# The last two graph layers in one block of 64 graphs, and each block's first rows made in the block before

**Trace summary.** How to read it: one execution, slowest core, us unless ns; L and a number is a source line. 1 busy time by engine, 2 the same in 40 slices (tenths; PEclk the granted TensorE clock), 3 DMA queues, 4 the chain that set the end, 5 groups by cost and what they waited for, 6 DMA issues and landing times. The chain is left out here.

```text
span 3158.4 us, 75330 instructions
## 1 busy us (share of the span) xinstructions
PE 3036.0 (96%) x24768; PEld 2804.0 (89%) x24768; DVE 2406.2 (76%) x8049; ACT 1985.8 (63%) x5779; POOL 2002.5 (63%) x2271
## 2 busy tenths in 40 slices
PE   7999997899999999799999999979999997999998
PEld 7999997788888887688888888869999997999997
DVE  5888887688888887677777777757777775777776
ACT  3444443789889888788888888844444443333332
POOL 4777776344344343577777777747777775666666
PEclk9999999999999999899999999989999998999999
DMA  3222222677777776556555556541222212222222
GB/s 111 92 93 93 92 93 89 210 249 250 252 253 247 253 251 234 189 200 205 205 202 206 196 202 210 190 132 61 68 68 68 68 61 71 92 92 92 92 93 80
DMA packets 303410, 474.28 MB, mean 150 GB/s; under 512 B 24496, under 2 KB 196784, under 8 KB 303024
## 3 DMA queue, kind: packets, MB, share of 16 engines
q1 hardware_dynamic: 303024, 469.47, 44.2%
HBM read 168.17 MB, written 75.50 MB: 77 GB/s over the span
## 5 line engine op out<-in xcount | busy, mean ns | idle before, releaser
L1162 ACT ACTIVATE l_probs<-l_neg_scores,l_neg_max 128x256 f32<-128x256 f32 x1536 | 766.9, 505 | 11.1 <-DVE l_neg_max L1339 6.6
L1339 DVE CUSTOM_DVE_ANT_0 l_neg_scores<-l_s_ps,l_sbias 128x256 f32<-128x256 f32 x1536 | 568.8, 419 | 138.3 <-PE l_s_ps L1541 138.2
L1553 PEld LDWEIGHTS l_m_ps<-l_ident_r,l_probs_r 128*128 128x128 f32 x3072 | 298.7, 141 | 52.4 <-issue 37.9
L1349 DVE COPY l_probs_t<-l_m_ps 128x512 f32<-128x512 f32 x448 | 301.7, 685 | 55.6 <-PE l_m_ps L1553 51.2
L1553 PE MATMUL l_m_ps<-l_ident_r,l_probs_r 128*128 128x128 f32 x3072 | 331.7, 246 | 5.7 <-DMA l_probs_r<-l_probs 5.5
L1035 POOL TENSOR_TENSOR l_fold<-l_neg_scores 128x1024 f32<-128x1024 f32 x96 | 228.0, 2375 | 168.1 <-DVE l_neg_max L1339 163.5
L1162 ACT ACTIVATION_READ_ACCUMULATOR l_probs<-l_neg_scores,l_neg_max 128x1 f32 x1536 | 296.7, 193 | 0.0
L1517 PE MATMUL l_m_ps<-l_ht_hi,l_w_hi 128*128 128x256 f32 x1152 | 225.0, 304 | 2.8 <-DVE l_ht_lo L1315 2.8
L1541 PE MATMUL l_s_ps<-l_qk 32*128 32x256 f32 x3072 | 220.9, 401 | 0.9 <-DVE l_neg_max L1339 0.8
L1541 PEld LDWEIGHTS l_s_ps<-l_qk 32*128 32x128 f32 x3072 | 139.4, 184 | 82.6 <-issue 77.9
L1570 PE MATMUL l_m_ps<-l_probs_t,l_v 128*32 128x256 f32 x3072 | 205.8, 385 | 5.2 <-DVE l_probs_t L1349 2.9
(11 more groups left out here) (276 smaller groups left out, 9073.3 us busy)
## 6 DMA issues: line engine op xcount, KB each, us to landing
l_probs_r<-l_probs SPq DMA_DIRECT2D x768, 256.0 KB, 2.8
graph_adj<-in_adj SPq DMA_DIRECT2D x160, 256.0 KB, 4.3
x<-graph_out SPq DMA_DIRECT2D x96, 384.0 KB, 3.4
graph_x<-x SPq DMA_DIRECT2D x96, 384.0 KB, 4.0
l_h_r<-graph_h SPq DMA_DIRECT2D x62, 384.0 KB, 3.0
graph_x<-in_x SPq DMA_DIRECT2D x32, 384.0 KB, 4.4
l_res<-in_x SPq DMA_DIRECT2D x32, 384.0 KB, 3.8
l_res<-x SPq DMA_DIRECT2D x32, 384.0 KB, 4.5
```

The costliest lines, as they stand in the source:

```text
L1162: nc.scalar.activation(probs[u % 2][:, n, t], neg_scores[u % 2][:, n, t], ACT.Exp, bias=neg_max[b % 2][:, head, t:t + 1], scale=-1.0, accu ...
L1339: nc.vector.tensor_tensor_reduce(neg_scores[u % 2][:, n, t], s_ps[n][:, t], sbias[b % 2][:, t], -scale, LARGE, ALU.add, ALU.min, neg_max[b ...
L1349: nc.vector.tensor_copy(probs_t[u % 2][:, n].rearrange("p k n -> p (k n)"), bank[:]).then_inc(freed, 1)
L1553: done = nc.tensor.transpose(bank[:, at:at + P].bitcast(F32R), probs_r[u % 2][:, n, t, k * P:(k + 1) * P], ident_r[:])
```

**Old kernel.**

| what | before |
|---|---|
| time, median of 3 | 3163.13 us (3161.14 to 3163.28) |
| time of the profiled execution | 3160.16 us |
| its span | 3158.4 us |
| TensorE matmul busy | 3036.0 us (96%) |
| VectorE busy | 2406.2 us (76%) |
| GpSimd busy | 2002.5 us (63%) |
| ScalarE busy | 1985.8 us (63%) |
| mean granted TensorE clock | 0.983 of full |

**Reference program.**

```python
def layer0(x, adj):                    # h = relu(layernorm(x)) ahead of each of layers 0 to 3
    u = h @ h.T / sqrt(384); p = softmax(u); delta = p * adj
    attn = delta / (sum(delta, rows) + 1e-10)
    ctx = upper(attn) @ (h @ W_left.T + b_left) + diag(attn) * (h @ W_self.T + b_self) \
        + lower(attn) @ (h @ W_right.T + b_right)
    return relu(layernorm(ctx) * gamma + beta)
...
h = relu(layernorm(x)); x = x + layer0(h, adj)           # L0
h = relu(layernorm(x)); x = x + masked_attention(h, adj)  # L1, 12 heads
h = relu(layernorm(x)); x = x + attention(h, bias=adj)    # L2, 12 heads and an output projection
h = relu(layernorm(x))
for n in range(2):                                        # L3: two layers of the form of L0 (3a, 3b)
    h = layer0(h, adj)  # with the weights of n, no layernorm ahead of the second
x = x + h
return x
```

**Change tried.**

- Layers 3a and 3b become one call of `digcn_stage` with 64 graphs: one set of constants and semaphores, both layers' weights resident, the second layer's split after graphs 1 to 3. The residual has two buffers.
- The first rows of a block are loaded, normalised and put into `h_sb` by the block before it, in its last graphs (for the first block, at its head, ahead of the weight splits and without the wait for the bias vectors).
- In `digcn_stage` the scores of the first graph no longer wait for its weight splits; each projection waits for its own matrix.
- The last graph of a `digcn_stage` is scaled, shifted and finished on VectorE, half by half, into a buffer of its own.

```diff
+    def make_power(self, pool, layer):
+        if layer == len(self.sources):
+            return
+        n = self.head(layer)
+        pool.wait_ge(self.head_stats, 3 * n)
+        wait(pool, self.head_ready, 2 * (n - 1))
+        pool.tensor_scalar(self.var[:], self.mv[:, :, 1], LN_EPS_PRE, None, ALU.add).then_inc(self.head_pow, 1)
+        pool.tensor_scalar(self.neg_mean[:], self.mv[:, :, 0], -1.0, None, ALU.mult).then_inc(self.head_pow, 1)
+        pool.wait_ge(self.head_pow, 3 * n - 1)
+        pool.tensor_tensor(self.rstd[:], self.var[:], self.minus_half[:], ALU.pow).then_inc(self.head_pow, 1)
+        pool.wait_ge(self.head_pow, 3 * n)
+        pool.tensor_tensor(self.shift[:], self.neg_mean[:], self.rstd[:], ALU.mult).then_inc(self.head_made, 1)
+    def normalise(self, act, layer):
+        n = self.head(layer)
+        act.wait_ge(self.head_made, n)
+        for t in range(RT):
+            act.activation(self.h_sb[:, t], self.x_sb[:, t], ACT.Relu, bias=self.shift[:, t:t + 1],
+                           scale=self.rstd[:, t:t + 1]).then_inc(self.head_ready, 1)
...
-def digcn_layer(nc, tag, graphs, src, adj, weights, handover, layer, biases, gamma, beta, residual, dst, norm):
...
+    first = layers[0].index == 0
+    total = graphs * len(layers)
...
             def load_res(b):
-                wait(sp, out_made, b)
-                sp.dma_start(res_sb[:], rows(residual, b)).then_inc(res_loaded, 16)
+                if b >= total or of(b).residual is None:
+                    return
+                wait(sp, out_made, b - 1)
+                sp.dma_start(res_sb[b % 2][:], rows(of(b).residual, b % graphs)).then_inc(res_loaded[b % 2], 16)
...
             def store(b):
                 sp.wait_ge(out_made, b + 1)
-                sp.dma_start(rows(dst, b), out_sb[:]).then_inc(stored, 16)
-            if layer == 0:
-                handover.load_first(sp, 0)
+                out = handover.biased_sb if b + 1 == total else out_sb
+                sp.dma_start(rows(of(b).dst, b % graphs), out[:]).then_inc(handover.stored[of(b).index], 16)
...
+            for b in range(total):
+                if b + 2 < total and of(b + 2).norm:
                     load_front(b + 2)
-                if not last:
+                elif b + 2 == total and following < len(handover.sources):
+                    sp.wait_ge(h_ready, 2 * (total - 1))
+                    handover.load_rows(sp, following)
+                if b + 1 < total:
                     load_adj(b + 1)
-                if not first:
+                if b > 0:
                     store(b - 1)
-                    if residual is not None:
-                        load_res(b)
-                if left > 1 and not norm:
+                    load_res(b + 1)
+                if b + 2 < total and not of(b + 2).norm:
                     load_front(b + 2)
-            for_graphs(sp, graphs, graph, peeled=3)
-            sp.wait_ge(ht_ready, 2 * graphs)
-            sp.wait_ge(delta_made, 2 * graphs)
-            handover.load_first(sp, layer + 1)
-            store(graphs - 1)
-            if layer + 1 == len(handover.sources):
-                sp.wait_ge(stored, 16 * graphs)
+                if b > 0 and b == mats + 1 and len(layers) > 1:
+                    sp.wait_ge(w_split, mats * len(layers))
+                    weights.load(sp, layers[-1].index + 1)
...
             made = make_constants(nc, pool, ident, upper, lower, consts_made)
             assert made == n_consts
             pool.memset(minus_half[:], -0.5).then_inc(half_made, 1)
-            pool.wait_ge(half_made, 1)
-            pool.wait_ge(vec_loaded, 16 * 5)
+            if first:
+                pool.memset(handover.minus_half[:], -0.5).then_inc(half_made, 1)
+            pool.wait_ge(half_made, 2 if first else 1)
             def pre_power(b):
-                if norm:
-                    pool.wait_ge(pre_steps, 3 * b + 3)
-                    wait(pool, h_ready, 2 * b)
-                    pool.tensor_scalar(pre_var[:], pre_mv[:, :, 1], LN_EPS_PRE, None, ALU.add).then_inc(pre_pow, 1)
-                    pool.tensor_scalar(pre_mean[:], pre_mv[:, :, 0], -1.0, None, ALU.mult).then_inc(pre_pow, 1)
-                    pool.wait_ge(pre_pow, 3 * b + 2)
-                    pool.tensor_tensor(pre_rstd[:], pre_var[:], minus_half[:], ALU.pow).then_inc(pre_pow, 1)
-                    pool.wait_ge(pre_pow, 3 * b + 3)
-                    pool.tensor_tensor(pre_shift[:], pre_mean[:], pre_rstd[:], ALU.mult).then_inc(pre_made, 1)
+                if b == total:
+                    handover.make_power(pool, following)
+                if b >= total or not of(b).norm:
...
-            def graph(b, parity, first, left):
+            if first:
+                handover.make_power(pool, 0)
+            pre_power(1)
+            for b in range(total):
                 for n in range(2):
                     split_proj(b, n)
                 make_denom(b)
                 split_proj(b, 2)
                 split_dt(b)
                 split_proj(b, 3)
-                if not first:
+                if b > 0:
                     scale_rows(b - 1)
                     shift_rows(b - 1)
-                if left > 1:
+                if b + 2 <= total:
                     pre_power(b + 2)
                 post_power(b)
-            pre_power(0)
-            pre_power(1)
-            for_graphs(pool, graphs, graph, peeled=3)
-            scale_rows(graphs - 1)
-            shift_rows(graphs - 1)
...
-            def graph(b, parity, first, left):
-                last = left == 0
+            if first:
+                handover.normalise(act, 0)
+            split_ht(0)
+            for m in range(mats):
+                copy_weight(0, m)
+            normalise(1)
+            for b in range(total):
...
+            def finish_last(b):
+                dve.wait_ge(out_made, b)
+                for t in range(RT):
+                    dve.wait_ge(normed_made, 2 * b + t + 1)
+                    nc.vector.tensor_tensor(scaled[:, t], normed[:, t], gamma_sb[:, b // graphs],
+                                            ALU.mult).then_inc(gamma_done, 1)
+                for t in range(RT):
+                    dve.wait_ge(gamma_done, b + t + 1)
+                    nc.vector.tensor_tensor(scaled[:, t], scaled[:, t], beta_sb[:, b // graphs],
+                                            ALU.add).then_inc(beta_done, 1)
+                if of(b).residual is not None:
+                    wait_residual(dve, res_loaded, b)
+                for t in range(RT):
+                    dve.wait_ge(beta_done, b + t + 1)
+                    if of(b).residual is None:
+                        done = nc.vector.tensor_scalar(handover.biased_sb[:, t], scaled[:, t], 0.0, None, ALU.max)
+                    else:
+                        done = nc.vector.scalar_tensor_tensor(out=handover.biased_sb[:, t], in0=scaled[:, t],
+                                                              scalar=0.0, in1=res_sb[b % 2][:, t], op0=ALU.max, op1=ALU.add)
+                done.then_inc(out_made, 1)
...
+            if first:
+                handover.make_stats(nc.vector, 0)
+            split_ht(0)
+            for m in range(mats):
+                split_weight(0, m)
+            dve.wait_ge(consts_made, n_consts)
+            maxima(0)
+            pre_norm(1)
+            store_proj(0, 0)
+            for b in range(total):
                 weigh(b)
                 store_proj(b, 1)
                 weigh_end(b)
@@ -604,42 +729,37 @@
                 store_dt(b)
                 for n in range(3, 3 * RT):
                     store_proj(b, n)
-                if left > 1:
+                if b + 2 <= total:
                     pre_norm(b + 2)
                 invert_sums(b)
-                if not last:
+                if b + 1 < total:
                     split_ht(b + 1)
                 add_self(b)
-                if not last:
+                if b + 1 < total:
                     maxima(b + 1)
+                if b + 1 == total:
+                    finish(b - 1)
                 add_self_end(b)
-                if not last:
+                if b + 1 < total:
                     store_proj(b + 1, 0)
-                if not first:
-                    finish(b - 1)
-            pre_norm(0)
-            split_weight(0)
-            split_weight(1)
-            split_ht(0)
-            split_weight(2)
-            dve.wait_ge(vec_loaded, 16 * 5)
-            dve.wait_ge(consts_made, n_consts)
-            pre_norm(1)
-            maxima(0)
-            store_proj(0, 0)
-            for_graphs(dve, graphs, graph, peeled=3)
-            finish(graphs - 1)
+                    if b > 0:
+                        finish(b - 1)
+                if 0 < b <= mats:
+                    for k in range(1, len(layers)):
+                        split_weight(k, b - 1)
+            finish_last(total - 1)
...
```

(179 more changed lines are left out.)

152 lines of the change are left out of this document (90 added, 62 removed).

**Outcome.** Faster: a run takes 1.3% less time than it did.

| what | before | after |
|---|---|---|
| time, median | 3162.14 us (4 runs) | 3119.36 us (4 runs, 3118.07 to 3125.34) |
| ratio of times, 95% interval | | 0.9871 [0.9858, 0.9883] |
| span of the profiled execution | 3158.4 us | 3116.4 us |
| TensorE matmul busy | 3036.0 us | 3037.7 us |
| mean granted TensorE clock | 0.983 | 0.989 |

A forecast was written before the change was run, and what follows sets the result against it. The prediction took the matrix engine (TensorE), busy 96% of the span, to set the time, with long pauses where blocks open. Its terms summed to about -49 us, less 2 us for extra work, giving 3116 us; range 3105 to 3132 us.

The forecast's parts named there:

- The joint of 3a and 3b: Between layers 3a and 3b: with no barrier and no constants between them, the 37.1 us gap becomes an ordinary graph, -21 us.
- The second layer's weight splits: In the joined layer 3: these splits move to graphs 1 to 3, onto engines with slack.
- Start: Kernel start: power chain freed from beta's load, rows ready near 10 us, scores not waiting for three weight splits; -9 us.
- The scores' freedom from the weight splits: Kernel start: scores no longer wait for three weight splits; counted within the start's -9 us, with no size of its own.
- Attention blocks: Two attention blocks: norm chain goes, identity, weight copies and barrier remain; -4 us each, one starts earlier, -10 us together.
- Opening of 3a: Where layer 3a opens: it loses its norm chain but still waits for constants, -7 us.
- Tail: Kernel end: six half-size VectorE operations of about 0.5 us each replace 4.21 us behind GpSimd, -2.5 us.
- The rival, a longer steady graph of all layers: Steady graphs: new load order or splits add 0.7 us to each of 96, about 3183 us; chance of slower 0.03.
- 2 us allowed for work put into busy graphs: Busy graphs: extra statistics and normalisation put into them take 2 us off the gain.

**Why the prediction was right, and where its terms were off.**

The main cause: the change takes pauses of TensorE out of the places where a block opens. TensorE's matmuls took 3036 us before and 3038 us after, and its time without a matmul fell from 122.4 to 78.7 us of the span; the waits ahead of the blocks' first transposes alone fell from 75.8 us (five blocks) to 30.7 us (four). By runs that put one part back each, three parts carry the gain of 42.8 us: the joining of the last two layers (as two blocks again the kernel lost 13 us), the place where the first rows of a block are made (back in the block that uses them, 13.6 us) and the freedom of the first power chain (which turns the statistics of the first rows into scale and shift) from the bias vectors (with that wait back, 9.8 us). These sum to 36 us. The traces add 3.3 us where VectorE now makes a block's last output: from layer 0's last product to the first operation of the next block took 9.7 us instead of 11.5, and the end 1.5 us less. The remaining 3 us are given to no part; the intervals of the ratios, 8 to 12 us wide, leave room for them.

- **The joint of 3a and 3b (the last two layers) was said to become an ordinary graph, -21 us. Right.** From the last context product of 3a to the first of 3b took 37.13 us before and 15.76 us after. What the sum didn't say is that this is the price against the old opening. In the new form an opening costs less: with the layers unjoined but all else as changed, the same step took 32.4 us. Gains at one place overlap, and the 21 us are the right term only because the new form was not counted there a second time.
- **The second layer's weight splits were said to go onto engines with slack. Wrong; this is the step that failed.** Graphs 2 to 4 of the joined layer took 16.8 to 17.1 us instead of 15.76, 3.7 us in all. VectorE is busy about three quarters of the time, but its idle time is short waits for TensorE's own results, between handovers that TensorE in turn waits for: from 2185 to 2590 us, in ordinary graphs, VectorE idled 85 us, 77 us of them in 116 such waits of 1.0 us at most. Moving ScalarE's copy left 3.2 us, moving VectorE's split to another place left 3.8 us and only changed which handover TensorE waited at, and leaving VectorE's split out left 0.05 us. In the changed kernel the split stands in front of the weighting by the adjacency, in VectorE's order:

```profile
2121.69 1.35 DVE L591 TENSOR_TENSOR l_w_lo<-w_raw,l_w_hi 128x1152 fp32r<-128x1152 f32 x1
...
2122.95 1.24 DVE L655 CUSTOM_DVE_ANT_0 l_delta<-l_exp,graph_adj 128x256 f32<-128x256 f32 x1
...
2124.60 0.66 PE L800 MATMUL l_dt_ps<-l_ident,l_delta 128*128 128x128 f32 x4 [0.77 <-DVE l_delta_sum L655]
```

  TensorE waits for the end of the weighting; such waits make 2.9 of the 3.7 us. The price of 3.7 us was worth paying: the joining shortens the step between the two layers by 16.6 us against two blocks in the new form.
- **Start, -9 us. Right: -9.6.** The cause is the one named: the rows' statistics were ready early, and only a wait for vectors that the chain doesn't use held the power back. With that wait alone put back, the first transposes moved from 8.7 to 17.6 us. The scores' freedom from the weight splits, named beside it, gave next to nothing by itself: with the wait back and the scores still free, layer 0's first context product ended 0.8 us earlier than before the change and its last at 534.58 us, against 534.65. What it gives together with early rows no run shows. In the changed kernel the scores begin at 11.49 us and the weight splits end at 15.63, so up to about 4 us of the 9.6 may need it (an estimate from these lines):

```profile
11.49 1.01 PE L777 MATMUL l_u_ps<-l_ht_hi 128*128 128x256 f32 x3 [1.31 <-DVE l_ht_lo L611]
11.73 3.90 DVE L591 TENSOR_TENSOR l_w_lo<-w_raw,l_w_hi 128x1152 fp32r<-128x1152 f32 x3 [0.30 <-ACT l_w_hi L521]
```

  The size is that of one pair of executions: in the six traced kernels with the early power chain, whose first transposes all began at 8.6 to 8.7 us, the first context product ended at 31.4 to 33.4 us, and the copy of the first weight began at 10.5 to 12.0 us. In the kernel before, it ended at 41.3 us.
- **Attention blocks, -10 us together. Too large: -7.9.** The pauses ahead of the first transposes fell by more than that, from 17.8 to 10.8 us (1.8 us of it by layer 0's shorter finish) and from 12.3 to 7.1 us. But the first projections then waited 3.1 us in each block for the second weight's split, where they had waited 1.4 us for the low part of the rows. The sum had no such term. It comes from the new order, in which ScalarE copies the second weight behind the split of the rows, and not from the early rows: with the rows made in the block that uses them again and that order kept, the wait was 3.0 us. Before the change, after it, and with the rows back in their own block:

```profile
PE l_m_ps L1517 <- DVE l_ht_lo L1315: 2.8, 2, 1.4
```

```profile
PE l_m_ps L1644 <- DVE l_w_lo L1420: 6.2, 2, 3.1
```

```profile
PE l_m_ps L1631 <- DVE l_w_lo L1408: 5.9, 2, 3.0
```

  No run puts the old order beside early rows, so what it would give back stays open.
- **Opening of 3a, -7 us. Right: -6.3**, with the constants ending the wait (4.1 us, where the rows had ended one of 12.0 us), as said.
- **Tail, -2.5 us. Too large: -1.5.** The last output began at 3153.05 us before (the prediction has it made then) and was ready at 3154.0. The six half operations took 3.0 us as estimated (from 3108.93 to 3111.9), but the change also puts the finish of the last graph but one ahead of the final scale on VectorE, and GpSimd's power, which runs beside it, took 1.39 us instead of 0.71: the final scale came 0.7 us later behind the last product.
- **The rival, a longer steady graph of all layers, did not come:** ordinary graphs are 15.76 us in 3a, 15.96 us in 3b and 15.95 us in layer 0 in both kernels, but for the three with a weight split.

The terms asked for 47 us of the span and 42 came. What was missing is in the main the graphs 1 to 31 of 3a (4.4 us longer as a whole, 3.7 us of it VectorE's splits, against 2 us allowed for work put into busy graphs), 2 us in the attention blocks and 1 us at the tail. That the whole came within 3.4 us of the forecast is no luck in the large terms, whose places and causes were the ones named. The attention term is in part luck: its pauses fell by 12.2 us instead of 10, and 3.4 us came back in a wait that the sum did not have.

**What to carry to other kernels.**

Where one engine bounds the kernel, read its few longest waits and ask of each opening what ends it: rows, constants, weights, vectors; then count the next wait in line, since it is what remains when the first is gone (here the identity, 17.9 us in two blocks, and the constants, 4.1 us). Join stages that repeat one program before shortening their openings: 37.1 us became 32.4 us by the shorter opening and 15.8 us by having none. Work moved into a pipeline's steady graphs is not free on an engine that is three quarters busy, if its free time lies in pieces between handovers; leave the work out once to learn its price.

**What the runs showed of the hardware.**

GpSimd's small operations took longer here beside VectorE operations that read two operands from SBUF, the on-chip memory. The mask that ends 3a's constants took 1.52 us in the kernel before, while VectorE split weights, and 0.41 us after, with VectorE idle:

```profile
2096.55 1.52 POOL L104 TENSOR_SCALAR_AFFINE_SELECT l3a_lower<-l3a_lower 128x256 f32<-128x256 f32 x1
```

```profile
2077.75 0.41 POOL L99 TENSOR_SCALAR_AFFINE_SELECT l_lower<-l_lower 128x256 f32<-128x256 f32 x1
```

The early rows are not the cause of this gain. With the rows of 3a made in its own opening again, but VectorE's weight splits still behind the split of the rows, the mask took 0.41 us too:

```profile
2090.13 0.41 POOL L99 TENSOR_SCALAR_AFFINE_SELECT l_lower<-l_lower 128x256 f32<-128x256 f32 x1
```

So it was the new order of the splits that also made the constants quicker, which nobody had asked of it.

The power of the last graph shows the same, 0.71 us before and 1.39 us beside VectorE's residual operation. It goes the other way too: VectorE's weighting took 1.24 us beside GpSimd's subtraction and 0.42 us elsewhere. The weight split is not needed for that: in every second ordinary graph of 3a and nearly every graph of 3b one of the two weightings takes 1.23 or 1.24 us, and in 3a those graphs still take 15.76 us:

```profile
2188.78 1.23 DVE L655 CUSTOM_DVE_ANT_0 l_delta<-l_exp,graph_adj 128x256 f32<-128x256 f32 x1
```

The Trainium skill, "SBUF — State Buffer", section "Who interferes with whom", says that a VectorE instruction with two inputs in SBUF contends with a GpSimd instruction that reads SBUF, and that the lock on their shared ports is exclusive; these durations agree with it.
